# At most two scatters in flight, and twelve row buffers in the expert passes instead of six

## The chip, the cores and the metric

The kernel runs on one core of one Trainium2 chip. The metric is device time of one execution in microseconds (us). The core has five engines with a program each: TensorE (PE; its weight loads are counted apart as PEld), VectorE (DVE), ScalarE (ACT), GpSimd (POOL) and SyncE (SP), and 16 DMA engines. The engines order each other by semaphores that only count up.

## The reference

The inputs are x and adj of shape (128, 128, 128): 128 sequences of 128 tokens of 128 numbers, with a graph for each sequence. Two residual blocks follow each other.

```python
    def _L0_gnn_ref(seq_data, graph, e_weight, Wx, Wh, b):
        beta = jnp.einsum('bld,du->blu', seq_data, e_weight)
        norm = jnp.maximum(jnp.sum(graph, axis=2), EPS)
        beta = beta / norm[:, :, None]
        agg = jnp.einsum('blu,blm->bmu', beta, graph)
        ...
        def step(h, x):
            h = jnp.tanh(x @ Wx + h @ Wh + b)
            return (h, h)
        _, ys = jax.lax.scan(step, h0, jnp.swapaxes(agg, 0, 1))
        return jnp.swapaxes(ys, 0, 1)

    def _L0_ffn_ref(x, gate_w, gate_b, w1, b1, w2, b2, gamma, beta):
        gate_logits = x @ gate_w + gate_b
        topk_vals, topk_idx = jax.lax.top_k(gate_logits, K)      # K = 2 of E = 16 experts
        topk_w = jax.nn.softmax(topk_vals, axis=-1)
        h = jax.nn.relu(jnp.einsum('bsh,ehf->bsef', x, w1) + b1)  # F = 256
        expert_out = jnp.einsum('bsef,efh->bseh', h, w2) + b2
        ...
        y = x + moe                                              # moe: the two chosen, weighted
        mu = jnp.mean(y, axis=-1, keepdims=True)
        var = jnp.var(y, axis=-1, keepdims=True)
        return (y - mu) / jnp.sqrt(var + EPS) * gamma + beta
    x = x + _L0_gnn_ref(_layernorm(x, axis=-1), adj, ...)
    x = x + _L0_ffn_ref(_layernorm(x, axis=-1), ...)
```

## The kernel before

There are 16,384 tokens, in 128 blocks (tiles) of 128. The kernel computes for each token only the two experts that its gate chose, so it sorts the tokens by expert. It does that with row-wise DMA transfers in DRAM.

**First part, up to about 310 us.** After loads and the aggregation over the graph come the 128 steps of the recurrence. Four steps make a group; there are 32 groups (`NQ`). Each group of four tiles gets its layernorm, gate logits and its two experts on DVE, which also computes for each token the row that it will have among all rows sorted by first expert (line 695, semaphore `s_d`). POOL then sends the four tiles: `scatter` (line 212) is one indirect DMA that writes 128 rows, each to the place that an index names. A row is 136 numbers (`W_A`, 544 bytes: the token's vector, weights, positions), so a scatter here moves 68 KB into `dram_a` (rows_by_first in the trace). POOL's turn in a group is: the reciprocal standard deviation of a later group (line 320, one small instruction, on which DVE's line 612 waits), the wait for `s_d`, four scatters. The tiles stand in eight buffers `st` (`SLOTS`); each has a semaphore `s_sct[u]`, to which its four scatters add 16 each on landing, and DVE waits for it before it writes the buffer anew.

**Second part, from about 310 us.** The sorted rows are padded so that each block of 128 belongs to one expert; that makes 144 blocks (`NBLK`), done four at a time in 36 rounds (`NQUAD`; `quad` in the code), and all of it twice. In the first pass (r = 0) SP loads a round's four blocks from `dram_a` into a row buffer `R[:, u]`; PE transposes them (line 920), multiplies by the first expert's `w1` (line 931, eight matmuls of 128 x 128 for two blocks) and, after the relu on ACT (line 999) and DVE (line 1057), by `w2` (lines 944 and 947); DVE adds the weighted result to the row (line 1068); and POOL scatters the rows, now 392 numbers each (`W_B`, 196 KB a scatter), into `dram_b` (rows_by_second), sorted by second expert. In the second pass (r = 1) SP loads blocks of 196 KB from `dram_b`, the same arithmetic is done with the second expert, DVE and ACT do the last layernorm (lines 1078 to 1100), and POOL scatters 512 bytes of each row (64 KB a scatter) to the output in token order.

The rounds run over a ring of six row buffers (`RING`). Each buffer has a semaphore `e_sc[u]`; SP's load into a buffer waits until the scatters of its last use have landed. Each engine runs the rounds by `passes`: the first six and the last six rounds of a pass are written out, the others run in a loop of four turns with six rounds each. Between the passes SP waits for all scatters of the first. During the first pass it also issues 16 fills of `dram_b`'s padding rows (line 207), behind the first six rounds' loads. POOL's part of a round waits for `e_beta` (line 1108) and `e_acc` (line 1068) in the first pass, the latter before the first and the third scatter, and for `e_fin` (line 1100) once a round in the second; it does nothing else there. Lines 858 and 931 etc. are lines of the kernel before. `hold` waits for a semaphore on the engine named, and `sent`, `landed` in the diff are such semaphores.

## Time and profile before

| | |
|---|---|
| runs shown | 899.54, 902.19 and 902.63 us, median 902.19 |
| the profiled execution | 899.75 us, its span 898.0 us |
| PE, PEld busy | 606.7 us (68%), 536.2 us (60%) |
| DVE, ACT, POOL busy | 526.5 us (59%), 378.7 us (42%), 499.5 us (56%) |
| HBM read, written | 68.67 MB, 55.90 MB: 139 GB/s over the span |
| scatters, POOL busy with them | 128 in the recurrence, 127.0 us; 144 in the first pass, 146.0; 144 in the second, 140.9 |
| waits of ACT's relu (line 999) with releaser "remote" | 142.8 us |

The busy times are those of one profiled execution, as is the span. A scatter's time on POOL is that of the instruction which issues it, not of the transfer. "Remote" as the releaser of a wait means that the trace holds no instruction whose end explains it. Shares of the whole span mix the three stretches that send rows with the front of the kernel and with the seams between the parts.

### The profile page before, as it was taken

To read this page: it belongs to the slowest core of one execution; us is meant where nothing else is said; L and a number is where in the kernel's file an instruction comes from. 1 tells how busy PE (TensorE), PEld (TensorE's weight loads), DVE (VectorE), ACT (ScalarE), POOL (GpSimd) and SP (SyncE) were. 2 spreads that over 40 slices of the span, in tenths; PEclk is the share of its full clock that TensorE was granted. 3 is DMA by queue.
4 is the path that set the end of the run, shared out by engine and by line. 5 is a ranking of instruction groups with operands and counts; after the bars stand their busy time and mean duration, and the time that the engine had idled before them with its cause. 6 is when DMAs were issued, how large, how long until landed. Compare 5 with 4: busy or idle time off the path is not lost.

```text
span 898.0 us, 18471 instructions
## 1 busy us (share of the span) xinstructions
PE 606.7 (68%) x4140; PEld 536.2 (60%) x4141; DVE 526.5 (59%) x2695; ACT 378.7 (42%) x1186; POOL 499.5 (56%) x557
## 2 busy tenths in 40 slices
PE   3667888768876267686786778386666676767650
PEld 2555666556665167586775667386556575667650
DVE  6995877677677546555565545244455565555542
ACT  3995322223232044444343434164444464455530
POOL 4666777677776616655655555514454455544444
PEclk9999967787787579999999889678877898887785
DMA  7995752222221356544454443164344435334400
GB/s 231 301 293 148 260 148 84 69 86 73 76 73 38 97 172 229 170 151 148 157 160 148 134 138 121 44 193 126 115 141 134 135 110 149 116 118 128 134 31 11
DMA packets 115069, 121.06 MB, mean 135 GB/s; under 512 B 19017, under 2 KB 99613, under 8 KB 115008
## 3 DMA queue, kind: packets, MB, share of 16 engines
q1 hardware_dynamic: 95936, 76.79, 29.9%
q0 software_dynamic: 17920, 43.03, 13.5%
q10 hardware_dynamic: 1152, 0.56, 0.2%
q8 instruction: 21, 0.34, 0.2%
q14 instruction: 40, 0.33, 0.1%
HBM read 68.67 MB, written 55.90 MB: 139 GB/s over the span
## 4 chain that ended last, share of the span: by engine, by line
PE 26%; another core or an unknown queue 15%; ACT 7%; issue 7%; DVE 5%; ACTq 1%; POOL 1%; DMA 1%; SPq 0%; POOLq 0%; DVEq 0%
PE bank L931 12%; PE bank L947 10%; ACT hs L999 3%; PE bank L920 2%; ACT xT L980 2%; ACT wr L988 2%; DVE R L1068 1%; PE bank L944 1%; POOL out_dram L212 1%; DVE R L1100 1%; ACTq L194 1%; DVE fst L1078 1%; DVE R L1046 1%; DMA R<-rows_by_second 0%
## 5 line engine op out<-in xcount | busy, mean ns | idle before, releaser
L931 PE MATMUL bank<-xT,wr 128*128 128x128 f32 x1152 | 183.0, 310 | 130.6 <-ACT xT L980 111.7
L931 PEld LDWEIGHTS bank<-xT,wr 128*128 128x128 f32 x1152 | 163.7, 219 | 141.8 <-issue 104.3
L999 ACT ACTIVATE hs<-bank,wr 128x128 f32<-128x128 f32 x432 | 127.5, 370 | 261.3 <-remote 142.8
L212 POOL DMA_INDIRECT out_dram<-R x144 | 140.9, 979 | 170.6 <-DVE R L1100 126.3
L212 POOL DMA_INDIRECT rows_by_second<-R x144 | 146.0, 1014 | 122.0 <-DVE R L1068 82.4
L1068 DVE SCALAR_TENSOR_TENSOR R<-bank,R 128x128 f32<-128x128 f32 x288 | 87.3, 345 | 192.9 <-remote 96.4
L947 PE MATMUL bank<-W,hs 128*128 x1152 | 196.3, 311 | 0.0
L947 PEld LDWEIGHTS bank<-W,hs 128*128 128x128 f32 x1152 | 169.3, 211 | 6.2
L212 POOL DMA_INDIRECT rows_by_first<-st x128 | 127.0, 992 | 50.3 <-issue 36.9
L988 ACT COPY wr<-W1b 128x258 f32 x288 | 104.7, 425 | 16.7 <-PEq L802 16.5
L537 ACT ACTIVATE HT<-bank,bcol 128x128 f32<-128x128 f32 x128 | 47.0, 367 | 145.2 <-PE bank L450 101.4
L450 PEld LDWEIGHTS bank<-HT,Wh_sb 128*128 128x128 f32 x254 | 49.9, 231 | 72.5 <-ACT HT L537 55.8
L450 PE MATMUL bank<-HT,Wh_sb 128*128 128x128 f32 x254 | 67.5, 354 | 37.0 <-ACT HT L537 33.6
L944 PE MATMUL bank<-b2s,sel 128*128 128x128 bf16 x288 | 67.5, 234 | 18.1 <-ACT hs L999 8.7
L1057 DVE TENSOR_SCALAR hs<-bank,wr 128x128 f32<-128x128 f32 x144 | 43.6, 344 | 46.7 <-remote 30.3
L920 PE MATMUL bank<-ident,R 128*128 128x128 f32 x288 | 45.8, 284 | 32.1 <-DVE R L1046 19.6
L980 ACT COPY xT<-bank 128x512 f32<-128x512 f32 x72 | 43.0, 597 | 34.3 <-PE bank L920 24.4
L395 PE MATMUL bank<-aq,xs 128*128 128x128 f32 x256 | 38.4, 296 | 25.7 <-ACT xs L506 25.7
L920 PEld LDWEIGHTS bank<-ident,R 128*128 128x128 f32 x288 | 35.4, 148 | 34.2 <-issue 15.2
L395 PEld LDWEIGHTS bank<-aq,xs 128*128 128x128 f32 x256 | 32.5, 200 | 31.5 <-ACT xs L506 20.2
L1046 DVE TENSOR_SCALAR R<-R 128x128 f32<-128x128 f32 x144 | 39.9, 349 | 12.0 <-DMA R<-rows_by_first 12.0
L441 PE MATMUL bank<-AX,Ec 128*128 128x512 f32 (+1 forms) x64 | 45.2, 801 | 0.7 <-ACT AX L512 0.7
(134 smaller groups left out, 869.4 us busy)
## 6 DMA issues: line engine op xcount, KB each, us to landing
R<-rows_by_second SPq DMA_DIRECT2D x144, 196.0 KB
R<-rows_by_first SPq DMA_DIRECT2D x144, 68.0 KB
xq<-in_x_dram SPq DMA_DIRECT2D x32, 256.0 KB, 3.6
aq<-in_adj_dram SPq DMA_DIRECT2D x32, 256.0 KB, 4.2
x2r<-in_x_dram SPq DMA_DIRECT2D x32, 256.0 KB
rows_by_second<-filler SPq DMA_DIRECT2D x1, 3136.0 KB
rows_by_second<-filler SPq DMA_DIRECT2D x16, 196.0 KB
rows_by_second<-R POOLq DMA_INDIRECT x144
```

The costliest lines, as they stand in the source:

```text
L212: return nc.gpsimd.indirect_dma_start(dst, bass.IndirectOffsetOnAxis(ap=idx, axis=0), src, None, bounds_check=limit[n], oob_is_err=False)
L395: i = mm(ps_agg[u % 2][:, j * P:(j + 1) * P], xs[:, u % 2, j * P:(j + 1) * P], aq[:, u, j * P:(j + 1) * P], start=True, stop=True)
L450: mm(ps_rnn[u % 2][:, k * P:(k + 1) * P], Wh_sb[:, :], HT[:, h, ((k - 1) % QUAD) * P:((k - 1) % QUAD + 1) * P], start=False, stop=True, sk ...
L920: i = nc.tensor.transpose(ps_z[:, j * P:(j + 1) * P], R[:, u, j, C_Z:C_Y], ident[:, :])
L931: i = mm(ps_h[c][h][:, (j % 2) * P:(j % 2 + 1) * P], wr[:, u % 2, j, c * P:(c + 1) * P], xT[:, u % 2, j * P:(j + 1) * P], start=True, stop ...
L944: mm(o, sel[:, bass.ds(e[k], 1), :].rearrange("p o m -> p (o m)"), b2s[:, :], start=True, stop=False, skip_group_check=True)
L947: i = mm(o, hs[:, h, c, k * P:(k + 1) * P], W2[:, bass.ds(e[k], 1), c, :].rearrange("p o f -> p (o f)"), start=False, stop=c == 1, skip_gr ...
L980: nc.scalar.copy(xT[:, u % 2, :], ps_z[:, :]).then_inc(e_xe, 1)
L988: i = nc.scalar.copy(wr[:, u % 2, j, :], W1b[:, bass.ds(e, 1), :].rearrange("p o f -> p (o f)"))
L999: i = a(hs[:, h, c, k * P:(k + 1) * P], ps_h[c][h][:, k * P:(k + 1) * P], ACT.Relu, bias=wr[:, u % 2, 2 * h + k, F + c:F + c + 1])
L1046: i = v.tensor_scalar(R[:, u, j, C_Z:C_Y], R[:, u, j, 0:P], R[:, u, j, C_RSTD:C_RSTD + 1], R[:, u, j, C_NMR:C_NMR + 1], ALU.mult, ALU.add)
L1068: i = v.scalar_tensor_tensor(out=y, in0=ps_o[h][:, k * P:(k + 1) * P], scalar=R[:, u, j, w:w + 1], in1=y if r else R[:, u, j, C_Z:C_Y], op ...
```

## The change

Three things change. The row buffers of the expert passes are twelve instead of six, so the ring's loop makes one turn of twelve rounds between twelve that are written out ahead and twelve behind. The semaphores that count landed scatters, one for each buffer before, become two for each part: one for the even scatters and one for the odd ones. And before each scatter but the first two of each part POOL waits (`few`) until the last scatter but one has landed: scatter j of group n waits for its semaphore, that of j % 2, to stand at 32 n + 16 (j // 2). The other waits for landings (DVE's for `st`, SP's for `R`, the ends of the passes) name both semaphores in place of the buffer's own.

```diff
--- before.py
+++ after.py
@@ -31,7 +31,7 @@
     NE, _, F = w1.shape
     NBLK = P + NE
     NQUAD = NBLK // QUAD
-    RING = 6
+    RING = 12
     NIT = NBLK + 8
     NIN = NBLK + 4
     PAIRS = NE // 2
@@ -162,7 +162,7 @@
         s_kt = sem("s_kt")
         s_fill = sem("s_fill")
         s_fv = sem("s_fv")
-        s_sct = [sem(f"s_sct{i}") for i in range(SLOTS)]
+        s_sct = [sem("s_sct_even"), sem("s_sct_odd")]
         s_dd, s_ex, s_w1, s_hot, s_nm, s_cnt, s_pos, s_sel, s_red, s_d, s_den, s_chain = (
             sem("s_" + k) for k in ("dd", "ex", "w1", "hot", "nm", "cnt", "pos", "sel", "red", "d", "den", "chain"))
         padded, starts, tables = sem("padded"), sem("starts"), sem("tables")
@@ -211,6 +211,11 @@
         def scatter(dst, idx, src, n):
             return nc.gpsimd.indirect_dma_start(dst, bass.IndirectOffsetOnAxis(ap=idx, axis=0), src, None,
                                                 bounds_check=limit[n], oob_is_err=False)
+
+        def few(n, j, landed):
+
+            if j >= 2 or not (isinstance(n, int) and n < 1):
+                hold(nc.gpsimd, landed[j % 2], 32 * n + 16 * (j // 2))
 
         def beyond(q, n):
 
@@ -323,8 +328,9 @@
 
                 hold(pool, s_d, q + 1)
                 for j in range(QUAD):
+                    few(q, j, s_sct)
                     scatter(dram_a.ap(), st[:, u, j, C_POS1:C_POS1 + 1].bitcast(I32), st[:, u, j, :],
-                            ROWS).then_inc(s_sct[u], 16)
+                            ROWS).then_inc(s_sct[j % 2], 16)
 
             quads(pool, scale, SLOTS)
             pool.wait_ge(s_row, 1)
@@ -578,7 +584,8 @@
                 dve.wait_ge(s_x2[u % UN], 16 * (q - u % UN) // UN + 16)
                 if beyond(q, SLOTS):
 
-                    dve.wait_ge(s_sct[u], 64 * (q - u) // SLOTS)
+                    for sent in s_sct:
+                        dve.wait_ge(sent, 32 * (q - SLOTS + 1))
                 v.tensor_tensor(st[:, u, :, 0:P], ps_ht[:, :].rearrange("p (i d) -> p i d", i=QUAD),
                                 x2r[:, u % UN, :].rearrange("p (i d) -> p i d", i=QUAD), ALU.add).then_inc(s_x1, 1)
 
@@ -815,7 +822,7 @@
 
         e_beta = sem("e_beta")
         e_ld = [sem(f"e_ld{i}") for i in range(RING)]
-        e_sc = [sem(f"e_sc{i}") for i in range(RING)]
+        e_sc = [sem("e_sc_even"), sem("e_sc_odd")]
         e_z, e_zt, e_xe, e_wc, e_h, e_r0, e_r1, e_o, e_acc, e_bn, e_ag, e_ve, e_sd, e_f1, e_f2, e_fin, e_rs = (
             sem("e_" + k) for k in ("z", "zt", "xe", "wc", "h", "r0", "r1", "o", "acc", "bn", "ag", "ve", "sd", "f1",
                                     "f2", "fin", "rs"))
@@ -849,7 +856,8 @@
 
                 def quad(r, q, G, u, last):
                     if not (isinstance(G, int) and G < RING):
-                        sp.wait_ge(e_sc[u], 64 * (G - u) // RING)
+                        for sent in e_sc:
+                            sp.wait_ge(sent, 32 * (G - RING + 1))
                     rows = numbers(sp, sti[0:1, r, bass.ds(QUAD * q, QUAD)], ROWS - P)
                     for j, row in enumerate(rows):
                         if r == 0:
@@ -859,8 +867,8 @@
 
 
                 sp.wait_ge(tables, 1)
-                for u in range(SLOTS):
-                    sp.wait_ge(s_sct[u], 64 * NQ // SLOTS)
+                for sent in s_sct:
+                    sp.wait_ge(sent, 32 * NQ)
                 sp.wait_ge(s_fill, 32)
                 sp.wait_ge(padded, 16 * NE)
                 for r in range(2):
@@ -872,13 +880,13 @@
 
                         sp.wait_ge(padded_b, 16 * NE)
 
-                        for u in range(RING):
-                            sp.wait_ge(e_sc[u], 64 * NQUAD // RING)
+                        for sent in e_sc:
+                            sp.wait_ge(sent, 32 * NQUAD)
                     with sp.Fori(1 - r, NQUAD // RING) as J:
                         for u in range(RING):
                             quad(r, RING * J + u, RING * J + u + NQUAD * r, u, False)
-                for u in range(RING):
-                    sp.wait_ge(e_sc[u], 64 * 2 * NQUAD // RING)
+                for sent in e_sc:
+                    sp.wait_ge(sent, 32 * 2 * NQUAD)
 
 
             @block.gpsimd
@@ -891,13 +899,15 @@
                                 hold(pool, e_beta, G + 1)
                             if j % 2 == 0:
                                 hold(pool, e_acc, 2 * G + j // 2 + 1)
+                            few(G, j, e_sc)
                             scatter(dram_b.ap(), R[:, u, j, C_POS2:C_POS2 + 1].bitcast(I32), R[:, u, j, :],
-                                    ROWS).then_inc(e_sc[u], 16)
+                                    ROWS).then_inc(e_sc[j % 2], 16)
                         else:
                             if j == 0:
                                 hold(pool, e_fin, G - NQUAD + 1)
+                            few(G, j, e_sc)
                             scatter(out_rows, R[:, u, j, C_TOKEN:C_TOKEN + 1].bitcast(I32), R[:, u, j, C_Y:W_B],
-                                    P * P).then_inc(e_sc[u], 16)
+                                    P * P).then_inc(e_sc[j % 2], 16)
                 passes(pool, quad)
 
 
```

Two places in POOL's program. The names stand for waits on semaphores: `s_sct_even`, `s_sct_odd`, `e_sc_even` and `e_sc_odd` count landed scatters, `s_d` is DVE's line 695, `s_v2` what the rstd instruction needs; `e_acc` is line 1068, `e_beta` line 1108 and `e_fin` line 1100. `s_const` stands for constants that were written long before.

POOL where the sending of rows in the recurrence begins, in the kernel before (the rstd instructions of three groups, then the first group's four scatters):

```order
L361 AFFINE_SELECT sel<-sel 128x2048 [waits r_pool] x3
L320 TENSOR_TENSOR st<-ve,mhalf 128x4 [waits s_v2,r_pool]
L320 TENSOR_TENSOR st<-ve,mhalf 128x4 [waits s_v2] x2
L212 DMA rows_by_first<-st 135168x136 [waits s_d,s_const]
L212 DMA rows_by_first<-st 135168x136 x3
L320 TENSOR_TENSOR st<-ve,mhalf 128x4 [waits s_v2]
```

The same place in the changed kernel:

```order
L367 AFFINE_SELECT sel<-sel 128x2048 [waits r_pool] x3
L325 TENSOR_TENSOR st<-ve,mhalf 128x4 [waits s_v2,r_pool]
L325 TENSOR_TENSOR st<-ve,mhalf 128x4 [waits s_v2] x2
L212 DMA rows_by_first<-st 135168x136 [waits s_d,s_const]
L212 DMA rows_by_first<-st 135168x136
L212 DMA rows_by_first<-st 135168x136 [waits s_sct_even,s_const]
L212 DMA rows_by_first<-st 135168x136 [waits s_sct_odd,s_const]
L325 TENSOR_TENSOR st<-ve,mhalf 128x4 [waits s_v2]
L212 DMA rows_by_first<-st 135168x136 [waits s_const,s_sct_even,s_d]
L212 DMA rows_by_first<-st 135168x136 [waits s_sct_odd,s_const]
```

Nothing changes its place; the third scatter and all that follow have a wait of their own, and the rstd instruction stands behind the scatters that wait.

POOL at the seam of the two passes, in the kernel before (the last round of the first, the first of the second):

```order
L212 DMA rows_by_second<-R 135168x392 [waits s_const,e_acc,e_beta]
L212 DMA rows_by_second<-R 135168x392
L212 DMA rows_by_second<-R 135168x392 [waits e_acc,s_const]
L212 DMA rows_by_second<-R 135168x392
L212 DMA out_dram<-R 16384x128 [waits e_fin,s_const]
L212 DMA out_dram<-R 16384x128 x3
```

The same place in the changed kernel:

```order
L212 DMA rows_by_second<-R 135168x392 [waits e_acc,s_const,e_sc_even,e_beta]
L212 DMA rows_by_second<-R 135168x392 [waits e_sc_odd,s_const]
L212 DMA rows_by_second<-R 135168x392 [waits s_const,e_sc_even,e_acc]
L212 DMA rows_by_second<-R 135168x392 [waits e_sc_odd,s_const]
L212 DMA out_dram<-R 16384x128 [waits s_const,e_sc_even,e_fin]
L212 DMA out_dram<-R 16384x128 [waits e_sc_odd,s_const]
L212 DMA out_dram<-R 16384x128 [waits e_sc_even,s_const]
L212 DMA out_dram<-R 16384x128 [waits e_sc_odd,s_const]
```

Every scatter of both passes has a wait for a landing beside the waits that it had. Counted by the same listing, PE's program has 1458 rows before and 2398 after, since more rounds are written out.

## Rows read from the trace of the kernel before

**Rows 1.** Stretches: start:end, length, busy by engine, granted clock, DMA share, GB/s.

```profile
core 0: us, PE busy (x) PEld busy (x) DVE busy (x) ACT busy (x) POOL busy (x), PEclk, DMA share, GB/s
93.60:310.00 216.40, 159.69 (x904) 124.35 (x903) 153.27 (x1134) 57.69 (x171) 157.12 (x157) 0.77 0.34 102
329.00:579.60 250.60, 183.08 (x1394) 171.35 (x1392) 135.46 (x451) 103.46 (x313) 145.95 (x144) 0.90 0.46 150
602.60:891.00 288.40, 181.98 (x1330) 171.39 (x1329) 154.49 (x696) 135.56 (x464) 140.88 (x144) 0.83 0.38 113
585.60:602.60 17.00, 16.14 (x112) 15.32 (x113) 5.88 (x25) 12.20 (x38) 0.04 (x1) 0.78 0.67 219
```

**Rows 2.** Timeline, second pass before its first scatter: start, us, instruction.

```profile
595.55 1.06 PE L931 MATMUL bank<-xT,wr 128*128 128x128 f32 x8
...
600.42 1.06 PE L931 MATMUL bank<-xT,wr 128*128 128x128 f32 x8
```

**Rows 3.** Timeline, second pass, a run of eight scatters; brackets: idle before, releaser.

```profile
652.55 0.97 POOL L212 DMA_INDIRECT out_dram<-R  x1 [4.25 <-DVE R L1100]
...
654.67 1.14 ACT L999 ACTIVATE hs<-bank,wr 128x128 f32<-128x128 f32 x4 [0.40 <-issue]
...
655.11 0.97 POOL L212 DMA_INDIRECT out_dram<-R  x1 [0.30 <-issue]
...
659.68 0.61 DVE L1068 SCALAR_TENSOR_TENSOR R<-bank,R 128x128 f32<-128x128 f32 x2 [3.27 <-remote]
...
661.50 0.97 POOL L212 DMA_INDIRECT out_dram<-R  x1 [0.30 <-issue]
...
664.03 1.14 ACT L999 ACTIVATE hs<-bank,wr 128x128 f32<-128x128 f32 x4 [7.62 <-remote]
...
665.78 2.07 PE L931 MATMUL bank<-xT,wr 128*128 128x128 f32 x8 [8.17 <-ACT xT L980]
```

**Rows 4.** Scatters by destination: durations ns min/median/max, first and last start.

```profile
L212 POOL DMA_INDIRECT rows_by_first<-st x128: 966/974/1252, 93.6 to 309.5; - x128
L212 POOL DMA_INDIRECT rows_by_second<-R x144: 972/974/1480, 329.1 to 577.4; - x144
L212 POOL DMA_INDIRECT out_dram<-R x144: 970/972/1427, 602.6 to 888.9; - x144
```

**Rows 5.** Waits (us, times, longest): second pass (two), first pass, recurrence.

```profile
ACT hs L999 <- remote: 77.5, 11, 7.7
DVE R L1068 <- remote: 67.7, 25, 5.8
...
ACT hs L999 <- remote: 65.3, 19, 7.7
...
ACT HT L537 <- remote: 37.7, 11, 3.9
```

**Rows 6.** Chain of waits at the seam of the passes: start, us, what.

```profile
577.39 2.12 DMA rows_by_second<-R
...
581.99 3.59 DMA R<-rows_by_second
```

**Rows 7.** Timeline, second pass, behind rows 3.

```profile
666.61 1.14 DVE L1100 SCALAR_TENSOR_TENSOR R<-R,frs 128x128 f32<-128x128 f32 x4
...
668.53 0.97 POOL L212 DMA_INDIRECT out_dram<-R  x1 [6.06 <-DVE R L1100]
```

**Rows 8.** Timeline of POOL, recurrence, from one group to the next.

```profile
135.51 0.98 POOL L212 DMA_INDIRECT rows_by_first<-st  x1 [0.30 <-issue]
136.50 1.07 POOL L320 TENSOR_TENSOR st<-ve,mhalf 128x4 f32<-128x4 f32 x1
138.68 1.04 POOL L212 DMA_INDIRECT rows_by_first<-st  x1 [1.12 <-DVE st L695]
```

**Rows 9.** Waits of PE, whole span.

```profile
PE bank L920 <- DMA R<-rows_by_second: 12.5, 1, 12.5
```

**Rows 10.** Page, part 3: packets, MB, share of 16 engines.

```profile
q8 instruction: 21, 0.34, 0.2%
```

## The prediction, made before the changed kernel ran

> **What bounds the kernel now.** I read the busy times by stretch first [rows 1]. Three stretches hold the scatters: the recurrence (216.4 us, 32 groups of four tiles), the first expert pass (250.6 us, 36 rounds) and the second (288.4 us, 36 rounds). That is 6.76, 6.96 and 8.01 us a group or round. In none of them is an engine full: TensorE is busy 160, 183 and 182 us, GpSimd (POOL) 157, 146 and 141. The fourth row is 17 us at the start of the second pass in which no scatter runs. There TensorE is busy 16.1 of 17 us, although the DMA engines are at their highest share (0.67). Its pace there stands in [rows 2]: the same eight matmuls of line 931 come back after 600.42 - 595.55 = 4.87 us. So a round of the second pass costs 4.87 us without scatters and 8.01 us with them, though POOL only has 4 x 1.28 = 5.12 us of work in a round: the spacing of scatters back to back is (661.50 - 652.55) / 7 = 1.28 us [rows 3], 0.97 us of it the instruction [rows 4].
>
> The waits tell where the 3.1 us go [rows 5]: in the second pass ACT waits 77.5 us and DVE 67.7 us for something that has no recorded releaser ("remote"), in the first pass ACT 65.3 us, in the recurrence 37.7 us. [rows 3] shows one such time closely. Eight scatters follow each other from 652.55. After the first two, ACT's relu starts at 654.67 on time. After the third (655.11), DVE's line 1068 stands until 659.68 and ACT's line 999 until 664.03, both waiting for matmuls that TensorE's row has long ended; ACT goes on 2.53 us after the last scatter began (661.50), and TensorE follows at 665.78. The eight matmuls then take 2.07 us instead of 1.06 [rows 2, 3]: the clock has fallen to the lower level after the idle time. I read this as follows, and it is an inference: a run of scatters that overlap keeps TensorE's results from being signalled, from about the third scatter on, until the run is drained. Loads alone do not do it (the 17 us above).
>
> **The change, part by part.**
>
> *The wait before a scatter.* Of the 416 scatters all but the first two of each pass region now wait for the landing of the last but one. Each takes two prices. The landing: the only one that the trace shows is the last scatter of the first pass, 2.12 us from its start, when nothing else moves [rows 6]. The nearest row of a transfer among others is a load of a row block of the same size, issued behind three, 3.59 us [rows 6]. So a landing L lies between 2.12 and 3.59; I take 2.5, a quarter of the way, since the DMA engines are busy 0.34 to 0.46 of these stretches [rows 1] and a scatter of the second pass carries a third of the bytes. The start after a wait: the semaphore of line 1100 ends at 666.61 + 1.14 = 667.75 and the scatter that waits for it starts at 668.53, 0.78 us later [rows 3, 7], against 0.30 us between two scatters that wait for nothing [rows 3]. I take 0.78, since the new wait blocks POOL just like that one; the low bound is 0.30.
>
> So a scatter starts L + 0.78 = 3.28 us after the last but one, where it can now do so after 2.56. A pair costs 3.28 us, a round of two pairs 6.56 us (5.80 at L = 2.12, 8.74 at L = 3.59). Queued behind the waiting POOL are only later scatters and, in the recurrence, the small rstd instruction (line 320), on which DVE's line 612 waits, one group later. In the expert passes nobody waits for POOL but the loads that reuse a row buffer.
>
> By the Trainium skill, "DMA: Bandwidth & Descriptors", section "Anatomy of one DMA — SWDGE (gpsimd) path", such a DMA takes about 2.0 us and its bytes at 436 GB/s; for 200,704 bytes that is an estimate of 2.46 us. The measured 2.12 us is below it, so the row is kept as the low end; by the page, the two passes together would come out 2 x 2 x 36 x 0.04 = 6 us under my sum.
>
> *In the recurrence.* POOL's turn is today four scatters, rstd (1.07 us, directly behind the last scatter) and the wait for DVE's line 695 [rows 8]. With the wait, the third scatter starts at L + 0.78, the fourth 1.28 later, and 0.97 + 1.07 + 0.30 us until the next group may begin: 2.5 + 0.78 + 1.28 + 0.97 + 1.07 + 0.30 = 6.90 us, x 32 = 220.8 us against 216.4: **+4.4**. The pauses of TensorE here (37.7 us) may go, but POOL then is the bound, so nothing is gained.
>
> *In the first pass.* POOL's pace of 6.56 us is under today's 6.96: 36 x 6.56 = 236.2 against 250.6: **-14.4**, if the pauses shrink enough that TensorE keeps that pace. There is no scatter-free row of this pass; the nearest is the second pass's 4.87 us.
>
> *In the second pass.* 36 x 6.56 = 236.2 against 288.4: **-52.2**. TensorE's own pace is 4.87; to keep 6.56 it may still lose 1.69 of the 3.14 us that it loses today. A scatter that waits for the last but one meets at most one other in flight, which is where the first two of [rows 3] stand, and these did not hold ACT up.
>
> *Twelve row buffers.* Loads are not what is late: the one long wait for one is 12.5 us at the start of the second pass [rows 9], before any buffer is used twice. So the buffers give nothing by themselves: 0. They cover the slower POOL: a round's buffer is asked for again 12 rounds later instead of 6, so compute can run ahead of the scatters. Without that cover a late scatter would hold up the loads at once. At the start of the passes 48 loads go out instead of 24, and the 16 fills of line 207 wait behind them on SP; nobody needs the fills before the second pass.
>
> *The longer program.* The loops over rounds shrink from four turns of six to one turn of twelve, so the code is written out longer: TensorE's listing grows from 1458 to 2398 rows. Its fetches are 21 packets at 0.2% of 16 engines' time, so 0.002 x 16 x 898 / 21 = 1.4 us each [rows 10]; with some 14 more of them the cost lies between 0 (fetched ahead, as today's straight parts run without a wait that is put down to it) and 14 x 1.4 = 20 us. I take 0.
>
> Sum: +4.4 - 14.4 - 52.2 = -62.2 us. The profiled execution took 899.75 us (span 898.0 and 1.75 around it), 2.4 under the median of 902.19 and inside the runs' spread. 899.75 - 62.2 = 837.6, so **838 us**.
>
> **The rivals.** The sum hangs on L: one us more costs 2 x 36 + 2 x 36 + 32 = 176 us, so it decides at L = 2.5 + 62.2 / 176 = 2.85.
>
> *Paced by late landings (slower).* In a stream of scatters among loads L may be over 2.85; at 3.1 the change gives 943 us. For it: the 3.59 us of the load. Against: that load lay behind three others of its size.
>
> *The pauses stay (slower).* If what holds TensorE up is any scatter in flight, or POOL's work on it, the waits only make each run longer, and TensorE is held until its new end. At L = 2.3 the last of four starts 2.3 + 0.78 - 2.56 = 0.52 us later, the last of eight 1.56. Second pass: three rounds hold a run of eight and one of four, 12 x 2.08 = 25 us; first pass 36 x 0.52 = 19; recurrence 32 x 0.52 = 17: 961 us, and 939 at L = 2.12. It decides if the second scatter of a pair holds TensorE as the third does today. For it: at 1.28 us spacing and 2.12 us landing hardly more than two are in flight already, so the limit changes little in number. Against: [rows 3] after the first two.
>
> *The limit does not bind (no change).* If a wait that is met in time costs 0.30 us like none at all and L stays at 2.12, then 2.12 + 0.30 is under 2.56, the scatters stand where they stood, and the time is 899.75 us.
>
> *Half way (faster).* The pauses shrink only by a quarter and leave TensorE slower than POOL: 3.14 / 4 = 0.79 us less a round in the second pass, 36 x 0.79 = 28 us, nothing in the other two: 872 us.
>
> A rival by a page: the Trainium skill, same page, section "Latency and other measured facts", gives an HBM access 0.2 us on average and 2 us at high load. What it would do here is the late landing above: L = 2.12 + 1.8 = 3.92, so 837.6 + 176 x 1.42 = 1088 us as an estimate. No run here shows that load; the second row of [rows 6] stays under 3.92.
>
> **How the numbers follow.** POOL sets the pace and most pauses go, 838 us: 0.45. Half way, 872: 0.13. No change: 0.10. Pauses stay, 939 to 961: 0.20. Late landings: 0.12, of which 0.02 for the page's 1088. About 0.5% (4.5 us) is what a measurement of this kernel can tell from no change. Faster: 0.45 + 0.13 = 0.58; same: 0.10; slower: 0.32. The likeliest case's own range is 802 (L = 2.3) to 870 (L = 2.68). The wide range goes from 802 to 950: it leaves out the part of the first case below L = 2.3 (0.04), the upper half of the pauses that stay (0.10) and the late landings over L = 3.14 (0.06).
>
> **What would show it right or wrong.** Right: in the second pass scatters come in pairs with 3.2 to 3.4 us from one to the last but one, POOL waits for landings in every round, the "remote" waits of ACT and DVE fall from 77.5 and 67.7 us to under half, and the round takes 6.2 to 6.9 us; the recurrence stays within 10 us of 216; the first pass is shorter by 5 to 25 us. Wrong: the remote waits stay and end about 2.5 us after each run's last scatter (pauses stay); the distance to the last but one is over 3.6 us (late landings); the distance stays 2.56 (no bind); or loads of R become what TensorE waits for.

## The result, and the profile after

The changed kernel takes 916.12 us (median of 10 runs, 909.97 to 924.67); the kernel before took 900.07 (median of 10). The ratio is 1.017, with a 95% interval of 1.014 to 1.021: **slower by 1.7%**, where 838 us had been forecast. The profiled execution has a span of 911.1 us, 13.1 more than before.

Where the 13.1 us are, from the first scatter of each part to the first of the next (starts from the rows of scatters by destination, those of after here; before: [rows 4]):

```profile
L212 POOL DMA_INDIRECT rows_by_first<-st x128: 964/972/1252, 96.7 to 334.9; - x128
L212 POOL DMA_INDIRECT rows_by_second<-R x144: 971/972/1549, 352.6 to 620.4; - x144
L212 POOL DMA_INDIRECT out_dram<-R x144: 969/970/1487, 644.4 to 904.6; - x144
```

| stretch | before, us | after, us | difference | forecast |
|---|---|---|---|---|
| up to the first scatter | 93.6 | 96.7 | +3.1 | 0 |
| recurrence | 235.5 | 255.9 | +20.4 | +4.4 |
| first pass | 273.5 | 291.8 | +18.3 | -14.4 |
| second pass, to the end | 295.4 | 266.7 | -28.7 | -52.2 |

The 3.1 us up to the first scatter need no cause in the change: in the other runs that leave this part as it was, the first scatter starts between 93.6 and 97.2 us.

The busy times of after by stretch, in the columns of [rows 1]: the three stretches with scatters, then 60 us early and 60 us late in the first pass.

```profile
core 0: us, PE busy (x) PEld busy (x) DVE busy (x) ACT busy (x) POOL busy (x), PEclk, DMA share, GB/s
96.70:335.40 238.70, 160.71 (x904) 124.30 (x903) 153.24 (x1134) 57.67 (x171) 157.44 (x157) 0.77 0.31 93
352.60:623.00 270.40, 172.45 (x1393) 164.54 (x1392) 134.86 (x450) 103.43 (x313) 143.44 (x144) 0.84 0.42 140
644.40:907.00 262.60, 164.60 (x1331) 155.76 (x1329) 152.79 (x696) 136.11 (x464) 144.93 (x144) 0.86 0.40 121
380.00:440.00 60.00, 59.95 (x537) 58.99 (x536) 49.86 (x168) 39.20 (x122) 29.80 (x29) 1.00 0.52 167
560.00:620.00 60.00, 0.00 (x0) 0.00 (x0) 0.00 (x0) 0.00 (x0) 34.09 (x36) 0.50 0.24 87
```

From 380 to 440 us TensorE works without a gap (59.95 of 60 us, granted clock 1.00) and does 537 of the pass's 1393 matmuls, so 36 x 537 / 1393 = 13.9 rounds, 4.3 us each. POOL sends 29 scatters in that time, 7.25 rounds. From 560 to 620 us TensorE, DVE and ACT stand still, for all rounds are computed, and POOL sends the remaining ones alone. The engine that is behind is now POOL.

The waits of after in the second pass, then in the first (columns: us in total, times, longest):

```profile
POOL out_dram L212 <- DMA out_dram<-R: 61.3, 39, 3.5
POOL out_dram L212 <- issue: 53.8, 103, 3.5
...
PE bank L930 <- DMA R<-rows_by_second: 29.7, 14, 3.4
...
DVE R L1078 <- remote: 0.7, 1, 0.7
```

```profile
POOL rows_by_second L212 <- DMA rows_by_second<-R: 68.3, 52, 2.6
...
POOL rows_by_second L212 <- issue: 44.1, 81, 3.0
...
POOL rows_by_second L212 <- DVE R L1078: 29.0, 10, 16.8
```

The "remote" waits of [rows 5], 77.5, 67.7 and 65.3 us in the passes, are gone but for 0.7 us. POOL's waits for its own landings stand in their place. What one landing costs is read from the chain of waits of after (start, us, what): first three scatters of the first pass among loads (from 484.85), then two of its end, when no loads run (from 572.08), and last two of the second pass among loads (from 827.00).

```profile
484.85 2.97 DMA rows_by_second<-R
...
488.59 3.05 DMA rows_by_second<-R
491.64 0.02 issue
491.66 0.02 POOLq L186
491.68 0.53 issue
492.20 0.02 POOLq L186
492.22 0.04 issue
492.27 0.04 POOLq L185
492.31 0.10 issue
492.41 2.58 DMA rows_by_second<-R
...
572.08 2.60 DMA rows_by_second<-R
...
575.45 2.60 DMA rows_by_second<-R
...
827.00 5.04 DMA out_dram<-R
...
832.83 3.19 DMA out_dram<-R
```

The small pieces from 491.64 to 492.41 are the restart after a landing, 0.77 us. The trace holds 3007 of the 4608 increments of the two landing semaphores of the passes. Taken as the last one that it holds of each scatter, the flight from start to landing has a mean of 2.81 us in the first pass (median 2.60) and 2.67 in the second (median 2.24); the expectation of the short loads below has 2.76 for the second, which counts two updates at the kernel's end that are no landings. Sorted by what the loads took of the DMA engines during the flight, in the second pass 83 scatters with a share under 0.1 have a mean of 2.19 us, and 46 with a share of 0.5 or more 3.49. From that landing to the start of the scatter that waits for it the means are 0.93 and 0.97 us, more than the restart. POOL starts its scatters in program order: one whose landing came early still stands behind its neighbour, whose own wait lasts longer.

### The profile page after: what moved, and what is told of

It reads as the page before. It is cut to its first block, busy times and chain, and to the rows that moved or that the text cites. A ratio compares the mean times of both kernels' runs of the same rounds, so it can differ in the third digit from the quotient of the medians.

```text
span 911.1 us, 18301 instructions
## 1 busy us (share of the span) xinstructions
PE 582.1 (64%) x4140; PEld 516.2 (57%) x4140; DVE 524.7 (58%) x2695; ACT 379.0 (42%) x1185; POOL 501.2 (55%) x557
## 4 chain that ended last, share of the span: by engine, by line
DMA 18%; issue 16%; PE 14%; POOL 9%; ACT 3%; DVE 1%; POOLq 1%; SPq 0%; ACTq 0%; DVEq 0%
DMA rows_by_second<-R 12%; PE bank L941 7%; DMA out_dram<-R 6%; POOL out_dram L212 5%; PE bank L957 5%; POOL rows_by_second L212 4%; ACT hs L1009 2%; PE bank L930 1%; ACT xT L990 1%; PE bank L954 1%; ACT wr L998 0%; DMA R<-rows_by_second 0%; POOLq L186 0%; DVE R L1056 0%; DMA R<-rows_by_first 0%
## 5 line engine op out<-in xcount | busy, mean ns | idle before, releaser
L212 POOL DMA_INDIRECT rows_by_second<-R x144 | 143.4, 996 | 142.1 <-DMA rows_by_second<-R 68.3
L212 POOL DMA_INDIRECT out_dram<-R x144 | 144.9, 1006 | 139.3 <-DMA out_dram<-R 61.3
L957 PE MATMUL bank<-W,hs 128*128 x1152 | 186.7, 300 | 0.0
L941 PE MATMUL bank<-xT,wr 128*128 128x128 f32 x1152 | 165.3, 290 | 9.3 <-ACT xT L990 6.6
L957 PEld LDWEIGHTS bank<-W,hs 128*128 128x128 f32 x1152 | 160.6, 202 | 4.9
L941 PEld LDWEIGHTS bank<-xT,wr 128*128 128x128 f32 x1152 | 150.7, 204 | 14.5 <-ACT xT L990 10.6
L930 PE MATMUL bank<-ident,R 128*128 128x128 f32 x288 | 47.9, 292 | 148.8 <-DMA R<-rows_by_second 104.5
L401 PE MATMUL bank<-aq,xs 128*128 128x128 f32 x256 | 41.9, 317 | 26.0 <-ACT xs L512 26.0
L401 PEld LDWEIGHTS bank<-aq,xs 128*128 128x128 f32 x256 | 36.2, 220 | 31.6 <-ACT xs L512 19.7
L1067 DVE TENSOR_SCALAR hs<-bank,wr 128x128 f32<-128x128 f32 x144 | 43.3, 342 | 6.5 <-PE bank L941 4.8
L512 ACT ACTIVATE xs<-xq,scq 128x128 f32<-128x128 f32 x128 | 40.8, 393 | 10.7 <-POOL scq L319 10.4
```

Of the source, the lines that this page charges most:

```text
L212: return nc.gpsimd.indirect_dma_start(dst, bass.IndirectOffsetOnAxis(ap=idx, axis=0), src, None, bounds_check=limit[n], oob_is_err=False)
L401: i = mm(ps_agg[u % 2][:, j * P:(j + 1) * P], xs[:, u % 2, j * P:(j + 1) * P], aq[:, u, j * P:(j + 1) * P], start=True, stop=True)
L930: i = nc.tensor.transpose(ps_z[:, j * P:(j + 1) * P], R[:, u, j, C_Z:C_Y], ident[:, :])
L941: i = mm(ps_h[c][h][:, (j % 2) * P:(j % 2 + 1) * P], wr[:, u % 2, j, c * P:(c + 1) * P], xT[:, u % 2, j * P:(j + 1) * P], start=True, stop ...
L957: i = mm(o, hs[:, h, c, k * P:(k + 1) * P], W2[:, bass.ds(e[k], 1), c, :].rearrange("p o f -> p (o f)"), start=False, stop=c == 1, skip_gr ...
```

## The experiments

Each run is compared with runs of the kernel before on the same chip. Three of them (the two fills in both passes with six buffers, and the first with twelve) ran on a chip on which the kernel before takes 919.66 us; so their ratios count, not their times. "First to last scatter" is the length of a pass from the start of its first scatter to that of its last: 248.3 and 286.3 us in the kernel before, 267.8 and 260.2 in the changed one.

### The buffers alone

```diff
-    RING = 6
+    RING = 12
```

> Twelve row buffers alone, no limit on scatters. Theory A (the limit took TensorE's pauses away, the buffers did nothing): the pauses stay, ACT's relu waits 60 to 90 us for "remote" in the second pass, and the time is 893 to 907 us. Theory B (the buffers took the pauses away): these waits fall under 20 us and the second pass is shorter by 25 us or more, 875 us or less.

Measured: 891.56 us, ratio 0.990 (0.987 to 0.993). Its waits in the second pass:

```profile
ACT hs L999 <- remote: 76.5, 12, 7.8
DVE R L1068 <- remote: 61.5, 21, 7.6
```

The pauses stay, as theory A says; theory B falls. The buffers bring 1% by themselves, most of it in the first pass (242.2 us first to last scatter against 248.3). The same run shows that the longer program, which comes with the ring of twelve, costs nothing that shows beside this gain.

### The limit alone, with six buffers

```diff
-    RING = 12
+    RING = 6
```

(an edit of the changed kernel)

> The limit alone in all three stretches, six row buffers. Theory A: no pauses ("remote" under 5 us in both passes), scatters of both passes at 7.3 to 7.6 us a round as in the changed kernel, since their pace is that of landing plus restart; 908 to 925 us. Theory B: the pauses come back beside the slower scatters, 930 us or more.

Measured: 906.15 us, ratio 1.007 (1.004 to 1.010), a little under the range. "Remote" waits are 9.9 us in all, the passes 265.0 and 257.3 us. Theory A holds. The limit makes the scatters' pace; beside it the twelve buffers do harm rather than good (1.017 with them), though alone they gained 1%. Why they do harm is not shown by these runs. In the traces, TensorE's waits for loads of R from the second pass's rows are 84.6 us with six buffers, 33.0 of it the longest, and 104.5 with twelve, of which one, between the passes, is 74.8: the idle time moves to the first pass's end. POOL's passes are 3 us longer with twelve.

### The limit in one pass alone

In the second pass alone (an edit of the kernel before; the first pass and the recurrence keep their semaphores, one for each buffer; not shown: `few` as in the changed kernel, and SP's waits, for which SP's first six rounds of this pass are written out):

```diff
...
+                            few(q, j, e_out)
                             scatter(out_rows, R[:, u, j, C_TOKEN:C_TOKEN + 1].bitcast(I32), R[:, u, j, C_Y:W_B],
-                                    P * P).then_inc(e_sc[u], 16)
+                                    P * P).then_inc(e_out[j % 2], 16)
```

> The limit in the second pass alone, six row buffers. Theory A: recurrence and first pass as in the kernel before (about 235 and 274 us from first scatter to first scatter of the next), the second pass without pauses and 24 to 30 us shorter: 868 to 880 us. If the second pass gained in the changed kernel only because twelve buffers let TensorE run ahead: 890 us or more.

Measured: 870.85 us, ratio 0.967 (0.962 to 0.973); the second pass is 259.0 us, 27.3 shorter, and "remote" waits in it are 9.2 us. As theory A says. So the limit's gain in the second pass needs no buffers, and the other two limits together were a loss: with all three and six buffers the ratio is 1.007.

In the first pass alone (the same parts not shown):

```diff
...
+                            few(q, j, e_mid)
                             scatter(dram_b.ap(), R[:, u, j, C_POS2:C_POS2 + 1].bitcast(I32), R[:, u, j, :],
-                                    ROWS).then_inc(e_sc[u], 16)
+                                    ROWS).then_inc(e_mid[j % 2], 16)
```

> The limit in the first pass alone, six buffers. In the changed kernel the first pass took 268 us from its first scatter to its last, 248 in the kernel before. If that is the price of landings alone (flight 2.8 us and restart 0.78): 265 to 270 us here too, no "remote" waits in this pass, 1.5 to 2.5% slower than the kernel before on the same chip. If the 20 us came from something the other two limits or the buffers brought: 250 us or less, no slower than 0.5%.

Measured: 915.52 us, ratio 1.017 (1.012 to 1.023); the pass is 264.6 us without a "remote" wait in it. The limit of this pass accounts by itself for 16 of the 20 us that the pass lost in the changed kernel.

### What makes a landing late

```diff
-                            sp.dma_start(R[:, u, j, :], dram_b.ap()[bass.ds(row, P), :]).then_inc(e_ld[u], 16)
+                            sp.dma_start(R[:, u, j, 0:W_A], dram_b.ap()[bass.ds(row, P), 0:W_A]).then_inc(e_ld[u], 16)
```

(an edit of the changed kernel)

> The changed kernel, whose second pass loads only the first 544 bytes of each row instead of 1568 (left out: the part with the first expert's result, so the sums are not those of the reference). It tells what makes a landing late. If it is the loads beside it: flight from start to landing falls from a mean of 2.76 us to 2.3 to 2.5, and with it the round of the second pass from 7.4 to 6.4 to 6.9 us, 880 to 900 us in all. If it is something else (the scatters' own writes, the pacing of POOL): flight and round unchanged, 910 to 920 us.

Measured: 893.90 us, ratio 0.993 (0.990 to 0.995). The mean flight in the second pass falls from 2.67 to 2.34 us (over the 128 scatters that have increments in this trace), and with it the pass from 260.2 to 237.3 us; 0.33 x 71.5 pairs are 24 us. The loads beside a scatter make its landing late, and the landing makes the pass.

### Is it the landing, or the pace?

The limit frees TensorE, but it does two things: it holds the number in flight at two, and it puts the scatters farther apart. This run only does the latter, in the second pass of the kernel before (`e_idle` orders the fills among themselves; not shown: where it and `idle` are made):

```diff
...
+                            if j % 2:
+                                if not (isinstance(q, int) and q < 1):
+                                    hold(pool, e_idle, 2 * q + j // 2 - 1)
+                                g.memset(idle[:, j // 2, :], 0.0).then_inc(e_idle, 1)
```

> The kernel before, with a fill of 128 x 1024 numbers on POOL after each second scatter of the second pass instead of any wait for a landing; estimated at 1.08 us from the fill of 128 x 392 (0.415 us), so a pair takes about 1.28 + 0.97 + 1.08 + 0.2 = 3.5 us. Theory C (an unbroken run of scatters on POOL holds TensorE; any break of a microsecond frees it): pauses gone, "remote" under 15 us, second pass about 7.0 us a round, 860 to 880 us. Theory D (only a landed scatter frees TensorE, the break does nothing): pauses stay and last longer with the longer runs, 905 us or more.

Measured: 859.63 us, ratio 0.953 (0.948 to 0.958). The pass takes 247.8 us, with no "remote" wait in it. Theory D falls: TensorE needs no landing, and the fill is a cheaper break than the limit (247.8 us against 259.0).

The same with a shorter fill, and then with the short fill after every scatter (each an edit of the run before it):

```diff
-        idle = sb("idle", [P, 2, 1024])
+        idle = sb("idle", [P, 2, 400])
```

> As the run with the fill of 128 x 1024 after each second scatter of the second pass, but the fill is 128 x 400 (0.42 us by the fill of 128 x 392): a pair takes 1.27 + 0.97 + 0.42 + 0.17 = 2.83 us, a round 5.66. If any break of POOL's run of scatters frees TensorE: "remote" waits in the second pass stay near 0, the 248 us of its scatters become about 205, the time is 815 to 825 us. If the break must be of the length of 1 us, pauses come back in part: 840 to 880 us. If they come back whole, 900 us or more.

Measured: 889.63 us, ratio 0.987 (0.981 to 0.992): pauses are back, ACT's relu waits 60.0 us for "remote" in the second pass.

```diff
-                            if j % 2:
-                                if not (isinstance(q, int) and q < 1):
-                                    hold(pool, e_idle, 2 * q + j // 2 - 1)
-                                g.memset(idle[:, j // 2, :], 0.0).then_inc(e_idle, 1)
+                            if True:
+                                if not (isinstance(q, int) and q < 1 and j < 2):
+                                    hold(pool, e_idle, 4 * q + j - 1)
+                                g.memset(idle[:, j % 2, :], 0.0).then_inc(e_idle, 1)
```

> The fill of 128 x 400 after every scatter of the second pass: spacing 0.97 + 0.42 + 0.17 = 1.56 us, a round 6.24. If a break behind each scatter does as well as one behind each pair: second pass about 225 us, 835 to 845 us. If the two scatters of a pair did no harm and short breaks do not free TensorE: pauses, 870 us or more.

Measured: 843.19 us, ratio 0.936 (0.933 to 0.940), no "remote" wait in the pass, 228.5 us. Its timeline on POOL:

```profile
700.96 0.97 POOL L212 DMA_INDIRECT out_dram<-R  x1 [0.16 <-POOL idle L906]
701.92 0.45 POOL L906 MEMSET idle<- 128x400 f32 x1
702.54 0.97 POOL L212 DMA_INDIRECT out_dram<-R  x1 [0.17 <-POOL idle L906]
```

In this run a scatter every 1.58 us leaves TensorE alone.

### How far apart, and both passes

A fill after every scatter of both passes, of 400, 190 and 300 numbers a partition (the last with twelve buffers, and the first a second time with twelve; not shown: where `idle` and `e_idle` are made, and `RING`):

```diff
...
+                        if not (isinstance(G, int) and G < 1 and j < 2):
+                            hold(pool, e_idle, 4 * G + j - 1)
+                        g.memset(idle[:, j % 2, :], 0.0).then_inc(e_idle, 1)
```

> The fill of 128 x 400 after every scatter of both passes, no wait for a landing, six buffers. By the spacing of 1.58 us a round takes 6.32 us, 228 us for the 247 of the first pass, and the second pass as with the fill there alone (228): 818 to 830 us, if the first pass's scatters, three times as long in bytes, stop holding TensorE at the same spacing. If they need more: pauses in the first pass, 840 us or more.

Measured: ratio 0.908 (0.903 to 0.914), passes of 229.2 and 229.1 us. The first pass gains too. But "remote" waits of ACT's relu remain, 22.5 us in the first pass and 12.2 in the second, where the fill in the second pass alone left none at the same spacing.

> As the run before it, but the fill is 128 x 190, estimated at 0.27 us from the fills of 400 and 1024 (0.45 and 0.97 us), so the spacing is 0.97 + 0.27 + 0.17 = 1.41 us. That is the mean spacing of the pairs with a short break between them (2.83 / 2), in which pauses were back. If the rate of scatters over several decides: pauses again, 870 us or more. If it was the two back to back at 1.27 us: no pauses, a round of 5.64 us, 203 us for each pass, 770 to 800 us.

Measured: ratio 0.984 (0.979 to 0.989). Timeline and waits of the second pass:

```profile
700.97 0.97 POOL L212 DMA_INDIRECT out_dram<-R  x1 [3.74 <-DVE R L1105]
701.94 0.27 POOL L905 MEMSET idle<- 128x190 f32 x1
702.38 0.97 POOL L212 DMA_INDIRECT out_dram<-R  x1 [0.16 <-issue]
```

```profile
ACT hs L1004 <- remote: 75.3, 13, 8.0
...
DVE R L1073 <- remote: 66.5, 24, 4.5
```

At 702.38 - 700.97 = 1.41 us the pauses are whole again. No two scatters stand at 1.28 us here, and the run with the fill of 1024 had pairs at 1.27 us without pauses, so it is the rate over several that counts and not two back to back.

> The fill of 128 x 400 after every scatter of both passes, with twelve row buffers. If buffers matter only where scatters are late (they are paced at 6.32 us a round, TensorE's own pace is under that): within 8 us of the same with six buffers. If TensorE's run ahead of twelve rounds also crowds the loads onto the scatters: slower by more than 8 us.

Measured: ratio 0.902 (0.897 to 0.907), 828.23 us where the kernel before takes 919.66. The interval overlaps that of six buffers. This is the lowest ratio of the study. ACT's relu waits for "remote" 7.7 us in the first pass and 5.3 in the second.

> Fill of 128 x 300 after every scatter of both passes, twelve buffers: the fill is 0.37 us by those of 190, 400 and 1024 (0.28, 0.45, 0.97), the spacing 0.97 + 0.37 + 0.17 = 1.51 us, between 1.41 (pauses) and 1.58 (none). If the spacing above which TensorE is free lies under 1.51: a round of 6.04 us, 218 us for each pass, 2 to 3% under the run with 400 relative to the kernel before. If it lies above: pauses, and slower than the run with 400.

Measured: 835.98 us, ratio 0.927 (0.922 to 0.933), slower than with 400. The spacing is 1.50 us, and ACT's relu waits for "remote" 31.8 us in the second pass.

The second pass of all these kernels side by side (spacing from the timelines, waits of ACT's relu for "remote" in this pass):

| kernel | spacing of scatters in a run, us | "remote", us | first to last scatter, us |
|---|---|---|---|
| before | 1.28 | 77.5 | 286.3 |
| fill of 190 after each | 1.41 | 75.3 | 289.2 |
| fill of 400 after each second | 1.27 and 1.59, mean 1.43 | 60.0 | 278.4 |
| fill of 300 after each, twelve buffers | 1.50 | 31.8 | 244.0 |
| fill of 400 after each, second pass alone | 1.58 | 0 | 228.5 |
| fill of 400 after each, both passes | 1.58 | 12.2 | 229.1 |
| the same, twelve buffers | 1.58 | 5.3 | 228.0 |
| fill of 1024 after each second | 1.27 and 2.11, mean 1.69 | 0 | 247.8 |
| changed kernel (limit) | mean 1.82 | 0 | 260.2 |

DVE's wait for finished matmuls (line 1068 of before) has "remote" waits of 15.0 and 23.2 us in the two runs at 1.58 that aren't at 0, and of 43.3 at 1.50.

A rival to the rate is the number of scatters in flight. The DMA packets of the traces tell against it: a scatter ends with sixteen packets of four bytes, and counted from its start to the sixteenth, the packets taken in order of time, two or more are in flight for 94 of 288 us in the second pass of the kernel before (three for 3), and for 119 of 230 us with the fill of 400 in that pass alone (three for 5), which has no pauses.

## Why the prediction was wrong

**The pauses: right in the effect.** TensorE was freed as forecast, "remote" from 77.5 and 67.7 us to 0.7 and none, and POOL set the pace. The rival that the pauses stay (0.20) did not come.

**The step that failed is the price of a pair of scatters, L + 0.78 = 3.28 us.** It was measured as 267.8 / 71.5 = 3.75 us in the first pass and 260.2 / 71.5 = 3.64 in the second, 33 and 26 us more over the 71.5 pairs. Two terms of it were too small.

The landing L was put at 2.5, a quarter of the way between 2.12 and 3.59, by the mean DMA share of whole stretches and the smaller bytes of the second pass. The flights have means of 2.81 and 2.67: 0.31 x 71.5 = 22 us and 0.17 x 71.5 = 12. The mean share misled: the loads are not spread evenly, and in the second pass a scatter that falls among them takes 3.49 us on average and 2.19 otherwise.

The start after a landing was put at 0.78 for each scatter, as if each landing ended POOL's wait. On average a scatter started 0.93 and 0.97 us after its landing, which is about the other 11 and 13 us: uneven landings cost more than their mean, since a late one holds back the neighbour's scatter too. In the trace 45 and 66 scatters had their landing before the neighbour's instruction had ended, and start late by it, together 9 and 13 us a pass.

The rival "late landings" was to decide at L = 2.85, and had a chance of 0.12. By its sign it came, for the distance to the last but one is over 3.6 us in both passes; by its own size of L it did not, for both means are under 2.85. With the larger L alone the prediction's sum would still have come out faster, at 838 + 22 + 12 = 872 us and the recurrence's few. What turned the sign is that, the starts behind a neighbour, and the recurrence together. The measured time stands inside the wide range of 802 to 950 us, but the sign and the likeliest case were wrong.

The Trainium skill, "DMA: Bandwidth & Descriptors", section "Latency and other measured facts", with its 2 us at high load, was made a rival of 1088 us. The flights of the two passes agree in direction (5.04 us for one of them), not in size: the means stay under 2.9. Early in the recurrence, at a DMA share of 0.66, the mean is 4.0 us, near the 3.92 that the rival took for every landing. In the prediction's working from the Trainium skill's other figure, 196 KB stand for the scatters of both passes; those of the second carry 64 KB, so its 6 us don't hold for them.

**The restart of 0.78: right where a landing ends POOL's wait.** 0.77 us in the chain of after.

**The recurrence: +4.4 forecast, +20.4 measured.** The sum took the same L for all 32 groups, and counted one landing a group, that which the third scatter waits for. POOL's rows of the first two groups:

```profile
105.32 0.97 POOL L212 DMA_INDIRECT rows_by_first<-st  x1 [4.32 <-DMA rows_by_first<-st]
106.30 1.07 POOL L325 TENSOR_TENSOR st<-ve,mhalf 128x4 f32<-128x4 f32 x1
108.45 1.05 POOL L212 DMA_INDIRECT rows_by_first<-st  x1 [1.08 <-DVE st L702]
113.76 0.98 POOL L212 DMA_INDIRECT rows_by_first<-st  x1 [4.27 <-DMA rows_by_first<-st]
115.67 0.97 POOL L212 DMA_INDIRECT rows_by_first<-st  x1 [0.93 <-DMA rows_by_first<-st]
119.12 0.97 POOL L212 DMA_INDIRECT rows_by_first<-st  x1 [2.48 <-DMA rows_by_first<-st]
```

Here a wait precedes the fourth scatter of the first group, and the second, third and fourth of the next. These groups are where the time went. From the first scatter of the first group to that of the fifth it takes 41.3 us (96.7 to 138.0), in the kernel before 24.8: 16.5 of the 20.4 us. Loads and a fill run then,

```profile
rows_by_second<-filler SPq DMA_DIRECT2D x1, 3136.0 KB, 12.4
```

issued at 98.7 us, the DMA share is 0.66 in these 41.3 us, and the flights of these 16 scatters have a mean of 4.0 us, the longest 7.67. From the fifth group to the 29th the share is 0.23, the flights of the later groups have a mean of 2.44 us, and the pace is 7.11 us a group against 7.06 before: there the limit costs next to nothing, as forecast. So the failed step is the same, a landing priced by the mean of a stretch.

What stands behind POOL's wait was named and priced at nothing, the rstd instruction: the waits of the recurrence in after have a row that the kernel before lacks,

```profile
DVE lgs L619 <- POOL st L325: 61.4, 26, 8.9
```

DVE now waits for POOL (line 619 is line 612 of before), while POOL hardly waits for DVE any more (`s_d`: 1.9 us, before 13.4). But 39.7 of the 61.4 us lie between the fifth group and the 29th, where the pace is as before, so these hardly cost anything. No run separates the recurrence's limit. That it costs about 20 us is read from the trace, from the limit in the second pass alone, where it was taken out and the recurrence's first to last scatter took 217.3 us against 238.2, and from the ratios, if the three limits add up: 1.007 - 0.967 - 0.017 = 0.023, some 20 us.

**The first pass: -14.4 forecast, +18.3 measured.** A gain needed a pair under 248.3 / 71.5 = 3.47 us, so L under 2.69 even if each landing ended a wait. Its margin was 0.2 us, less than the doubt in L.

**The buffers: 0 forecast.** They gave -1.0% alone and about +1% beside the limit (1.017 / 1.007). That they cover POOL's slowness was right, but the cover gains nothing, as POOL ends last in any case: TensorE stands still at the end of each pass (560 to 620 us) instead of within it.

**The longer program: 0, right** as far as the buffers alone can show: they gain 1% with the longer program in it. Its fetches are 34 packets, 13 more than before, where some 14 were estimated.

**The inference on the mechanism was half right.** "A run of scatters that overlap" was the condition in the forecast. The runs show that the overlap isn't it: with the fill of 400 in the second pass more scatters overlap than in the kernel before (119 of 230 us against 94 of 288), and TensorE goes on. What goes with the pauses is how fast scatters follow each other over a run: in the second pass they are whole at 1.41 us, partly there at 1.50, and at 1.58 gone in one run and small in two (0, 12.2 and 5.3 us of ACT's relu). Why the runs at 1.58 differ, and what in the chip is overrun at that rate, is not shown.

## What to carry to other kernels

A wait for a landing is priced by flights among the transfers that run beside it; a flight from a quiet moment is only the floor, the mean share of a long stretch hides the crowded part of it, and landings that vary cost more than their mean where starts stay in order. Where the gain hangs on 0.2 us, the other sign deserves as large a chance. Where an engine is disturbed by the rate of another's work, spacing that work by a fixed small amount can be cheaper than waiting for its end: here 1.58 us a scatter against 1.82, and a ratio of 0.936 instead of 0.967 in the second pass. When a limit is put in all stages, look at each: it gained in the one where the pauses cost more than the wait for landings, and lost in the two where they cost less.

## What the hardware showed that was not expected

While indirect scatters from POOL follow each other at 1.28 us, ACT and DVE wait for finished matmuls for up to 7.7 us; at 1.58 us apart, or at the limit's mean of 1.82, they hardly do, whether the time between is filled with a small POOL instruction or not (the limit's waits are idle). The step is narrow: from 1.41 to 1.50 to 1.58 us the waits of ACT's relu in the second pass go from 75.3 to 31.8 to 0, 5.3 or 12.2 us. A landing took 2.19 us among few loads in the second pass, 3.49 among many, and up to 7.67 early in the recurrence. With the pauses gone, TensorE ran 60 us at a granted clock of 1.00 and 4.3 us a round in the first pass; over the whole of that pass the granted clock is 0.84, under the 0.90 of [rows 1], for TensorE stands still in its last 60 us.
